# Expert weights applied at the eviction, accumulating gathers and a reordered second attention

**Trace summary.** How to read it: one execution, slowest core, us unless ns; L and a number is a source line. 1 busy time by engine, 2 the same in 40 slices (tenths; PEclk the granted TensorE clock), 3 DMA queues, 4 the chain that set the end, 5 groups by cost and what they waited for, 6 DMA issues and landing times.

```text
span 892.0 us, 13791 instructions
## 1 busy us (share of the span) xinstructions
PE 691.7 (78%) x4798; PEld 391.4 (44%) x4799; DVE 524.3 (59%) x1242; ACT 382.5 (43%) x664; POOL 321.2 (36%) x339
## 2 busy tenths in 40 slices
PE   1689999999996999874066877788679839899980
PEld 0223333433335666763023433344274415677760
DVE  2479898898816595342597686776257202233326
ACT  1038878778771444332135454555311000233330
POOL 1644354342002004552876555520020760033340
PEclk9999999999995799998559797999858968999995
DMA  6424554755116001784567676632000230133317
GB/s 174 118 72 121 144 142 124 186 155 153 52 47 224 1 1 34 186 172 129 121 167 188 164 181 181 145 92 51 21 1 0 102 111 1 48 100 99 97 57 282
DMA packets 105116, 99.13 MB, mean 111 GB/s; under 512 B 20220, under 2 KB 91160, under 8 KB 104792
## 3 DMA queue, kind: packets, MB, share of 16 engines
q1 hardware_dynamic: 95224, 74.61, 30.4%
q0 software_dynamic: 8016, 21.02, 9.4%
q10 hardware_dynamic: 1808, 2.62, 1.1%
HBM read 45.90 MB, written 22.88 MB: 77 GB/s over the span
## 4 chain that ended last, share of the span: by engine, by line
PE 53%; issue 12%; POOL 10%; DVE 9%; DMA 5%; another core or an unknown queue 4%; SPq 3%; ACT 3%; POOLq 0%; DVEq 0%; ACTq 0%
PE O L351 9%; PE S L315 8%; PE ST L1055 5%; PE ST L623 3%; DVE mx L461 3%; POOL SD L202 3%; POOL SU L202 2%; POOL QKc L211 2%; PE M L1072 2%; PE S L1072 2%; PE M L399 2%; POOL QKs L220 2%; PE M L393 2%; PE ST L633 2%
## 5 line engine op out<-in xcount | busy, mean ns | idle before, releaser
L461 DVE TENSOR_REDUCE mx<-S 128x2 f32<-128x512 f32 x384 | 251.3, 682 | 67.6 <-PE S L315 66.4
L243 ACT ACTIVATE PX<-ST 128x1024 f32<-128x1024 f32 x192 | 196.6, 1026 | 121.6 <-PE ST L323 115.6
L315 PE MATMUL S<-QS 62*128 62x256 bf16 (+1 forms) x768 | 154.0, 297 | 62.1 <-DMA QS<-QKs 33.0
L323 PE MATMUL ST<-QS 64*128 64x256 bf16 (+1 forms) x768 | 143.6, 283 | 5.2 <-DMA QS<-mxT 4.7
L315 PEld LDWEIGHTS S<-QS 62*128 62x128 bf16 (+1 forms) x768 | 49.5, 99 | 178.7 <-issue 89.1
L351 PE MATMUL O<-PX,VA 128*32 128x256 f32 x1536 | 118.6, 397 | 1.5 <-ACT OS L235 1.2
L1124 POOL DMA_INDIRECT yt<-QKc,DI x39 | 38.0, 974 | 99.4 <-ACT QKc L1105 97.0
L323 PEld LDWEIGHTS ST<-QS 64*128 64x128 bf16 (+1 forms) x768 | 55.0, 98 | 20.6 <-issue 7.8
L590 POOL DMA_INDIRECT PX<-xn,TI x32 | 34.5, 1078 | 81.9 <-DVE GI L854 61.3
L1055 PE MATMUL ST<-EGU,Cb 128*128 x156 | 54.0, 470 | 0.3 <-ACT Cb L1095 0.3
L183 POOL TENSOR_TENSOR X<-X,rd 128x256 f32<-128x256 f32 x16 | 11.6, 727 | 118.0 <-ACT rd L251 118.0
(11 more groups left out here) (271 smaller groups left out, 1213.8 us busy)
## 6 DMA issues: line engine op xcount, KB each, us to landing
QS<-QKs SPq DMA_DIRECT2D x192, 128.0 KB
xe<-spare SPq DMA_DIRECT2D x13, 387.0 KB, 4.2
PX<-xe SPq DMA_DIRECT2D x39, 129.0 KB
Cb<-in_ctx SPq DMA_DIRECT2D x32, 128.0 KB
EGU<-in_ew SPq DMA_DIRECT2D x16, 256.0 KB, 4.2
on<-OS SPq DMA_DIRECT2D x32, 128.0 KB
ye<-QKc SPq DMA_DIRECT2D x32, 128.0 KB
QS<-yt SPq DMA_DIRECT2D x8, 512.0 KB, 10.5
```

The costliest lines, as they stand in the source:

```text
L243: e.activation(M["PX"][pair % 4][:, :], M["ST"][pair % 2][:, :], ACT.Exp, scale=A.scale).then_inc(A.exp, 1)
L315: got = e.matmul(M["S"][n % 2][:, 256 * a:256 * a + 256], QS[:, 0, 128 * a:128 * a + 128], QS[:, 1, :], start=True, stop=True)
L323: got = e.matmul(M["ST"][(NP * t + k // 2) % 2][:, 512 * u + 256 * a:512 * u + 256 * a + 256], QS[:, 1, 128 * a:128 * a + 128], QS[:, 0, : ...
L461: e.tensor_reduce(M["mx"][b % 2][:, :, A.row_of_max(head)], M["S"][n % 2][:, :].rearrange("p (a s) -> p a s", a=2), AX.X, ALU.max, negate= ...
```

**Starting point.**

- median of 3 runs: 888.14 us (883.75 to 888.97)
- profiled execution, its own time: 893.99 us, span 892.0 us
- PE / DVE / ACT / POOL busy, share of the span: 78% / 59% / 43% / 36%
- second attention, 416 to 646 us: 230 us of the span
- expert loop of the first mixture, 363 to 416 us: 53 us of the span
- DMA moved: 99.13 MB, mean 111 GB/s

**Task.**

```python
# first mixture (tokens flat, T = 2048 rows of 256)
scores = sigmoid(flat @ gate_w.T)
topk_idx, topk_w = route_tokens(scores, bias_corr)   # 4 experts a token, weights sum to 2.5
pos   = ...                                          # place of the token in its expert
valid = pos < 128
xe = zeros((32, 128, 256)).at[e_flat, pos].set(flat[tok], mode='drop')
h  = relu2(einsum('ecd,ehd->ech', xe, up_w))
ye = einsum('ech,edh->ecd', h, down_w)
gathered = where(valid, ye[e_flat, min(pos, 127)], 0) * topk_w
routed   = gathered.reshape(T, 4, 256).sum(axis=1)
out      = routed + relu2(x @ shared_up_w.T) @ shared_down_w.T
# second attention, for each batch and each of 8 heads
qk  = einsum('bhdq,bhdl->bhql', qh, kh) * scale
ret = einsum('bhql,bhdl->bhdq', softmax(qk), vh)
out = gamma * ret
```

**Modification.** The routing weights are normalized and scaled in full (`wd`), written to device memory behind the token rows (`xn` gets 32 more columns), and come back with each expert's gathered rows. The copy that takes an expert's result out of PSUM multiplies each row with its weight. Rows of tokens over the capacity point to an added row of zeros. In the second attention the first two batches are still gathered into buffers and added by VectorE; for the other 14 the indirect transfers add straight into `X`, one of four in each of four steps. The value copies go from ScalarE to VectorE, several parts get another place in the step, the score lead is 14 heads instead of 12, and the pipeline has one step more.

```diff
+ROW0 = T + E0
-GATHERS = 8
+GATHERS = 12
 ...
-        self.lead = H + 12 if self.first else H + H // 2
+        self.lead = H + 12 if self.first else H + 6
 ...
-        return range(-5, NB + 3) if self.first else range(-6, NB + 2)
+        return range(-5 if self.first else -6, NB + 3)
 ... (attention_pool)
-        b0, b7 = t + 4, t + 6
+        b0, b7 = t + 4, t + 8
-        def gather(k):
-            w.wait_ge(A.ca, K0 * (b7 - 2) + k + 1)
-            e.indirect_dma_start(
-                out=M["GA"][K0 * (b7 % 2) + k], out_offset=None, in_=M["ye_d"],
-                in_offset=bass.IndirectOffsetOnAxis(ap=M["GI"][:, b7, k:k + 1], axis=0),
-                bounds_check=E0 * CAP - 1, oob_is_err=False).then_inc(A.ga[b7 % 2], 16)
+        def gathered(b, k):
+            w.wait_ge(A.ga[b % 4], A.ga0 + 16 * (K0 * (b // 4) + (k if b >= 2 else 0)))
+            rows = bass.IndirectOffsetOnAxis(ap=M["GI"][:, b, k:k + 1], axis=0)
+            if b < 2:
+                got = e.indirect_dma_start(out=M["GA"][K0 * b + k], out_offset=None, in_=M["ye_d"], in_offset=rows,
+                                           bounds_check=E0 * CAP, oob_is_err=False)
+            else:
+                got = e.indirect_dma_start(out=M["X"][:, b, :], out_offset=None, in_=M["ye_d"], in_offset=rows,
+                                           bounds_check=E0 * CAP, oob_is_err=True, compute_op=ALU.add)
+            got.then_inc(A.ga[b % 4], 16)
+        if not A.first and t < -4:
+            for k in range(K0):
+                gathered(t + 6, k)
+        steps = [(b7 - k, k) for k in range(K0) if not A.first and b7 - k >= 2 and within(b7 - k)]
 ... (attention_act, second attention: rows_out at m == 1, first cut at m == 2, VA copies gone)
-                    if within(b2):
-                        w.wait_ge(A.vt, b2 + 1)
-                        w.wait_ge(A.pv, NQ * (b2 - 1))
-                        for a in range(2):
-                            got = e.activation(M["VA"][b2 % 2][:, a, 0:H, 0:32:NQ],
-                                               M1[:, 128 * a:128 * a + 128].rearrange("p (r k) -> p k r", k=H), ACT.Copy)
-                        got.then_inc(A.va, 1)
 ... (attention_pe, second attention)
-                if k == 1 and within(b2):
+                if k == 1 and within(b6):
+                    output(b6)
+                if k in (2, 3) and within(b4):
+                    values(b4, 1, k - 2)
+                if k == 3 and within(b2):
+                    maxima(b2)
+                if k == 5 and within(b2):
                     context(b2)
-                if k == 5 and within(b2):
-                    maxima(b2)
-                if k == 6 and within(b5):
+                if k in (6, 7) and within(b3):
+                    values(b3, 0, k - 6)
+                if k == 7 and within(b5):
                     denominators(b5)
-                if k == 7 and within(b5):
-                    output(b5)
-                if k == 1 and within(b4):
-                    values(b4, 1, 0, 1)
-                if k == 5 and within(b3):
-                    values(b3, 0, 0, 1)
 ... (attention_dve, second attention)
-        e.scalar_tensor_tensor(out=xb, in0=M["GA"][K0 * (b % 2) + k], scalar=M["wr"][:, b, k:k + 1], in1=xb,
-                               op0=ALU.mult, op1=ALU.add).then_inc(A.ca, 1)
+        e.tensor_tensor(xb, xb, M["GA"][K0 * b + k], ALU.add).then_inc(A.ca, 1)
-                if k == 1 and within(b0):
+                if k == 2 and within(b6):
+                    xb = M["X"][:, b6, :]
+                    w.wait_ge(A.pm, b6 + 1)
+                    e.scalar_tensor_tensor(out=xb, in0=M1[:, 0:256], scalar=M["tg"][:, 2:3], in1=xb,
+                                           op0=ALU.mult, op1=ALU.add).then_inc(A.x, 1)
+                if k == 2 and within(b0):
 ...
-                if 2 <= k < 6 and within(b6):
-                    gathered(b6, k - 2)
-                if k == 6 and within(b5):
+                if k == 5 and within(b2):
+                    w.wait_ge(A.vt, b2 + 1)
+                    w.wait_ge(A.pv, NQ * (b2 - 1))
+                    for a in range(2):
+                        got = e.tensor_copy(M["VA"][b2 % 2][:, a, 0:H, 0:32:NQ],
+                                            M1[:, 128 * a:128 * a + 128].rearrange("p (r k) -> p k r", k=H))
+                    got.then_inc(A.va, 1)
+                if 2 <= k < 6 and 0 <= b7 < 2:
+                    gathered(b7, k - 2)
+                if k == 7 and within(b5):
                     normalized(b5)
 ... (first mixture)
+    e.dma_start(rows[:, :, T:ROW0], M["wd"]).then_inc(G.wrow, 16)
-        w.wait_ge(G.et, x - GATHERS + 1)
+        w.wait_ge(G.ey, x - GATHERS + 1)
+        w.wait_ge(G.et, x - 7)
+    step(e.tensor_scalar(M["ws"][:, :], M["ws"][:, :], M["tg"][:, 1:2], 2.5, ALU.mult, ALU.mult))
+    step(e.tensor_tensor(wd, wd, M["ws"][:, :].unsqueeze(2).to_broadcast([P, NB, E0]), ALU.mult))
-    step(e.tensor_tensor(RW, of_batch(R), wd.unsqueeze(2).to_broadcast([P, NB, K, E0]), ALU.mult))
-    step(e.tensor_reduce(wt, RW, AX.X, ALU.add))
 ...
-            e.tensor_copy(M["YE"][y % 4], BK[5 + y % 2][:, 0:T]).then_inc(G.ey, 1)
+            e.tensor_scalar(M["YE"][y % 4], BK[5 + y % 2][:, 0:T], M["GX"][y % GATHERS][:, T + y:T + y + 1], None,
+                            ALU.mult).then_inc(G.ey, 1)
-    M["GX"] = [PXs[:, n // 4, T * (n % 4):T * (n % 4) + T] for n in range(GATHERS)]
+    M["GX"] = [PXs[:, :, :].rearrange("p a c -> p (a c)")[:, ROW0 * n:ROW0 * n + ROW0] for n in range(GATHERS)]
-    M["xn_d"] = nc.dram_tensor("xn", [NB * C, T], F32, kind="Internal").ap()
-    M["ye_d"] = nc.dram_tensor("ye", [E0 * CAP, T], F32, kind="Internal").ap()
+    M["xn_d"] = nc.dram_tensor("xn", [NB * C, ROW0], F32, kind="Internal").ap()
+    M["ye_d"] = nc.dram_tensor("ye", [E0 * CAP + 1, T], F32, kind="Internal").ap()
```

More of the change, by code:

```diff
@@ L56, with __init__ @@
 class Layer:
-    def __init__(self, name, H, R, sem, before=None):
+    def __init__(self, name, H, R, sem, before=None, gathers=None):
         self.name, self.first, self.H, self.R = name, name == "L0", H, R
@@ L91, in __init__ @@
             self.ca = one("ca")
-            self.ga = slots("ga", 2)
-        self.lead = H + 12 if self.first else H + H // 2
+            self.ga, self.ga0 = gathers, 16 * E0 // 8
+        self.lead = H + 12 if self.first else H + 6
     def steps(self):
-        return range(-5, NB + 3) if self.first else range(-6, NB + 2)
+        return range(-5 if self.first else -6, NB + 3)
     def where(self, k):
@@ L197, in attention_pool @@
             e.tensor_copy(part_of(S, 0), Q[:, :, :]).then_inc(A.cut0, 1)
-        gathers = range(K0) if not A.first and within(b7) else range(0)
-        def gather(k):
-            w.wait_ge(A.ca, K0 * (b7 - 2) + k + 1)
-            e.indirect_dma_start(
-                out=M["GA"][K0 * (b7 % 2) + k], out_offset=None, in_=M["ye_d"],
-                in_offset=bass.IndirectOffsetOnAxis(ap=M["GI"][:, b7, k:k + 1], axis=0),
-                bounds_check=E0 * CAP - 1, oob_is_err=False).then_inc(A.ga[b7 % 2], 16)
-        for k in gathers[0:2]:
-            gather(k)
+        def gathered(b, k):
[12 more added lines that the diff above has]
+        steps = [(b7 - k, k) for k in range(K0) if not A.first and b7 - k >= 2 and within(b7 - k)]
+        for b, k in steps[0:2]:
+            gathered(b, k)
         if within(b0):
@@ L214, in attention_pool @@
                 e.tensor_copy(part_of(S, 1), Q[:, :, :]).then_inc(A.cut1, 1)
-        for k in gathers[2:4]:
-            gather(k)
+        for b, k in steps[2:4]:
+            gathered(b, k)
         if within(b0):
@@ L273, in attention_act @@
                 if m == 1:
+                    if within(b2):
+                        rows_out(b2)
+                    if within(b4):
+                        values_out(b4, 0)
+                if m == 2:
                     if within(b0):
@@ L278, in attention_act @@
                         e.activation(part_of(S, 0), Q[:, :, :], ACT.Copy).then_inc(A.cut0, 1)
-                    if within(b4):
-                        values_out(b4, 0)
-                    if within(b2):
-                        w.wait_ge(A.vt, b2 + 1)
-                        w.wait_ge(A.pv, NQ * (b2 - 1))
-                        for a in range(2):
-                            got = e.activation(M["VA"][b2 % 2][:, a, 0:H, 0:32:NQ],
-                                               M1[:, 128 * a:128 * a + 128].rearrange("p (r k) -> p k r", k=H), ACT.Copy)
-                        got.then_inc(A.va, 1)
-                if m == 2 and within(b2):
-                    rows_out(b2)
                 if m == 3 and within(b0):
@@ L403, in attention_pe @@
     for t in A.steps():
-        b0, b2, b3, b4, b5 = t + 4, t + 1, t, t - 1, t - 2
+        b0, b2, b3, b4, b5, b6 = t + 4, t + 1, t, t - 1, t - 2, t - 3
         for k in range(H):
@@ L445, in statistics @@
         if not A.first:
```

(60 more changed lines are left out.)

**Predicted.** The prediction took the second attention's step of about 12 us to be set by TensorE and VectorE waiting for each other in order, neither full. It summed 888 − 16 + 2 = 874 us, range 857 to 893 us.

**After the run.** New time over old: 1.0461, so slower.

The changed kernel takes 928.68 us (median of 10 runs) against 886.86 us before, a ratio of 1.0461 with a 95% interval of 1.0422 to 1.0499: slower by 4.6%. The profiled executions agree, span 926.9 against 892.0 us.

A forecast was written before the change was run, and what follows sets the result against it.

The forecast's parts named there:

- moving the additions to the transfers: Second attention: four weighted additions leave VectorE, 2.4 us a step; with value copies added at 0.6 us, net 1.8 us less.
- The sum: Whole kernel: 888 us, less 16 us over 13 steps of the second attention, plus 2 us, giving 874 us.
- The way to slower that the prediction named: Second attention: accumulating gathers at three times the cost need 12.5 us of DMA a step, kernel about 900 us; slower 0.17.
- the 0.5 us that the prediction had for a gather: Second attention, software queue: four gathers were put at about 2.1 us of a step on all DMA engines.
- Longer issue on GpSimd: Second attention: with queueing, a possible addition to 12.5 us of DMA a step, making say 13 us.
- The first gathers of the attention stay as many: Start of the second attention: the number of first gathers was claimed unchanged; no time was given for them.
- The gain of the reordered step: Second attention: about half of 2.4 us of waits a step goes, 1.2 us, some 16 us over 13 steps.
- the longer pipeline: End of the second attention: its pipeline ends one short step later, costing 2 us.
- The 30.9 us of waits that the prediction halved: Second attention, some 13 steps: TensorE waits before scores 9.5, permutation 8.9 and maxima's transposes 12.5 us; 2.4 us a step.
- The first mixture was neutral: Expert stage: no net change expected from rows of 1152 instead of 1024 bytes, scaled copies and routing operations on VectorE.

**Why the prediction was wrong.**

The main cause: the fourth accumulating transfer of a batch was issued as the last of a step, and the batch's statistics, the first work of VectorE in the next step, wait for its landing. This wait closed a ring in which no engine was full, and a step took 15.1 us instead of 12.3. With nothing but the order of the four transfers turned, so that the fourth comes first in its step, the kernel took 890.7 us instead of 928.7, the wait of the statistics (473 to 633 us) went from 48.2 us to 0.0, and the step from 15.1 to 11.6 us.

- **Step that failed: moving the additions to the transfers was counted as relief alone (four additions, 2.4 us a step, off VectorE).** The sum let the step fall by 1.2 us and had no term for VectorE's wait on the transfers. The relief came, VectorE's work fell by some 2 us in a step. But the additions did not only change engine, they changed their place in the pipeline. Before, a batch was gathered in step t, added in step t + 1 and read by the statistics in step t + 2, so the landing had about a step of room. After, the last transfer of a batch leaves at the end of step t and is read first thing in step t + 1. The profile before could have shown it: its statistics waited 0.0 us, and the diff sets `b7 - 3 = t + 5` for the last transfer and `b0 = t + 4` for the statistics. The landing (2.8 us) and the last two issues of the step (3.4 us), which before ran beside the other work, became part of one ring of 14.9 us, together with the chain from the statistics over maxima, scores and exponentials to ScalarE's cut (7.4 us) and GpSimd's subtraction (1.3 us).
- **A share of the ring that stays open.** The reorder moved ScalarE's first cut behind one more group of exponentials, and the ring runs through it. GpSimd stood for it 23.8 us in 12 steps, so by an estimate an earlier cut would have shortened the ring by at most some 2 us a step, until the first two issues had become the limit. With the cut in its new place and only the order turned the loss was gone, so the cut alone does not make it; the late transfer with the cut in its old place was not run.
- **The way to slower that the prediction named had the direction but not the mechanism.** It was an overload of the DMA engines, by additions at three times the price of a gather, with 900 us as the outcome. The DMA engines were busy 0.65 of a step after, no more than the 0.66 to 0.72 before, so they did not set the step. An addition did cost more than a copy: with the fourth transfer last in its step the software queue was busy 11.8% of 926.9 us with additions and 10.0% of 902.3 us with copies, 19 us for 56 transfers or 0.34 us each, on top of the 0.5 us that the prediction had for a gather: about 1.6 times, not three. With the order turned the score matmuls waited 17.2 us for the small transfer of the maxima, but with copies in that order they waited 13.3 us too, so little of that is the additions' load.
- **"Longer issue on GpSimd" was there, but as a factor of the ring.** An accumulating issue took 1.57 us where a gather took 1.02. With transfers that copy instead of adding, in the same places, the kernel took 906.6 us, still slower than before, and the statistics still stood 36.4 us. With copies and the order turned it took 879.0 us, against 890.7 with additions in that order, and the step was the same (11.5 and 11.6 us).
- **"The first gathers of the attention stay as many" was wrong.** The first two steps issue 11 transfers instead of 8, and GpSimd's root of the variance of batch 0 comes behind them. The statistics of batch 2 began at 454.6 us instead of 440.2, those of batch 5 at 493.4 instead of 471.3. That is 22 us of the loss; seven steps to batch 12 added 19 us more, and some 6 us came back in the last steps, when the transfers had ended. Together these are the 35 us of the spans. With the order turned batch 5 came 9 us late, so 13 of the 22 us are the ring's, and the rest is the longer start and some 1.5 us by which the gathers began later in these traces.
- **The gain of the reordered step came near in size.** Predicted were 16 us less some 2 us for the longer pipeline. With the additions back on VectorE and the rest of the change kept, the kernel took 877.4 us, 10.5 us under the 887.9 us of before in the same runs, and its step was 11.0 us instead of 12.3: 1.3 us less where 1.2 were predicted. The 2 us for the longer pipeline did not show: from the last batch's statistics to the second mixture it took 53.8 us there and 54.0 us before. The waits before the maxima's transposes (12.5 us) and the permutation (8.9 us) fell to 0.0 and 1.8 us, and 11.7 us of waiting for the transfer of the maxima (3.6 us before) took part of their place. That run has the four additions on VectorE, though as lighter ones (0.42 to 0.47 us instead of 0.61), and the value copies too, so the gain does not need the relief that was predicted for it; that the size agrees is in part luck. How much of it belongs to which moved part was not tried. The 30.9 us of waits that the prediction halved were read a little too high: of the 9.5 us before the scores, the row puts 2.9 down to issue, in which TensorE waited for nothing that the profile shows.
- **The first mixture was neutral, as said:** from its first statistics to its last eviction it took 139.4 us before, 141.7 in this trace, and 139.8 to 141.0 in the traces of the four other runs, which all keep this part of the change.
- **The granted clock of TensorE**, a mix of its two levels of 1.2 and 2.4 GHz in each stretch, fell and came back with its stalls. These are the stretches from 473 to 593 us before, after, and with the order turned (the clock is the first number behind the engines):

```profile
473.00:593.00 120.00, 90.72 (x720) 48.36 (x716) 90.62 (x188) 63.95 (x111) 65.54 (x66) 0.90 0.65 162
```

```profile
473.00:593.00 120.00, 76.66 (x553) 39.98 (x552) 58.25 (x130) 52.40 (x73) 74.43 (x58) 0.75 0.64 139
```

```profile
473.00:593.00 120.00, 94.78 (x759) 48.75 (x757) 79.52 (x175) 66.96 (x97) 91.07 (x72) 0.89 0.83 175
```

Stretches of 15 us are too short to show this: with copies and the order turned two of them read 0.78 and 0.79, though the stalls were gone and the 120 us read 0.90. The score matmuls took 332 ns each at the lower clock, 290 before. The ring runs through them, so a part of its length may be the clock's; no run separates it from the stalls.

On the landing the Trainium skill, page "DMA: Bandwidth & Descriptors", section "Anatomy of one DMA — SWDGE (gpsimd) path", gives a fixed 2.0 us plus the bytes at 436 GB/s for a DMA issued from GpSimd. For the 128 KB of a gather that makes an estimate of 2.3 us. This case's trace shows more for an addition beside other transfers (DMA engines busy 0.65 of the step): 4.35 us from the start of the issue (533.64 us) to the statistics (537.99 us), 2.78 us of it after the issue's end. The same page, section "Rules for kernel authors", says that an accumulating transfer reads its target and writes it later, so that the earlier transfer's semaphore has to be waited for. The kernel does so: a batch's four additions stand in four steps one after the other, and the last one is the one to watch.

**What to carry to other kernels.**

When work moves from an engine to a transfer, look in the new schedule for the distance between the last issue and the first reader, and count the landing and the issues between them as one chain. An engine that waits at the head of its step stops everything that the kernel lists behind: a landing of 2.8 us and two issues in the wrong place cost more than the 2.4 us of additions that they replaced, and turning the order of four issues was worth 38 us. A price on an engine (0.55 us more for an issue) has to be asked for twice, inside the ring and outside it: of the four issues of a step only the two on the ring counted for its length. And when a step has become a chain of waits, add up one period between two equal events, and at each link check which of two waits ended last; what ended earlier is not on the ring.

**What the runs showed of the hardware.**

- An accumulating indirect transfer of 128 rows of 1 KB held GpSimd 1.57 us, a copy to the same place 1.04 us, a gather into a buffer 1.02 us. The 56 of them made 96 packets more each (13,392 against 8,016 on the queue, at the same 21.54 MB).
- It did not land later than a plain copy in the same place: 2.8 us after the issue's end, against 2.9 us for the copy, each the mean of 12 steps. So its extra cost here lay in the issue and in the load on the queue, not in the landing.
